# Attention block on one core: row maxima half an image ahead from high halves in triples, one stack buffer, a ring of 8, work placed by position

### Which function is being tuned?

```python
x_tok = transpose(x.reshape(B, C, H * W), (0, 2, 1))
res = layernorm(x_tok, norm_w, norm_b)
q, k, v = (einsum('bsc,hcd->bshd', res, W) + b for W, b in (Q, K, V))
attn = softmax(einsum('bshd,bthd->bhst', q, k) / sqrt(C), axis=-1)
o = einsum('bshd,hdc->bsc', einsum('bhst,bthd->bshd', attn, v), O_W) + O_b + x_tok
m = gelu(layernorm(o, ln2_w, ln2_b) @ W1.T + b1, approximate=False) @ W2.T + b2
out = m + o
```

### What was edited?

- The products for the maxima use the high halves alone, 32 rows each at the partition offset of their head; consecutive products are of different heads. They come in groups of three with one semaphore step for the group, and one reduction takes the group. In the prologue, groups of three alternate with groups of two in the banks of `scores_t`.
- The row maxima, the first layer norm, and the query and key products lie half an image (maxima) or one image (the others) ahead, where it was one and two images.
- There is one buffer for each stack where there were two; a half's stack is loaded when the exponentials of its last use are done.
- The ring of exponentials has 8 places in place of 4. `scores_t` has 2 banks in place of 3, `scores_q` 3 in place of 2.
- All side work, additions on GpSimd and value products included, is placed by (slot, position) in one `PLAN`; both square sums of the first layer norm are made on GpSimd, one image's worth each step. The value products lie at planned places, no longer two slots behind at the end of each slot.
- The hardware loops are unrolled.

```diff
-RING = 4
-BANKS_T = 3
+RING = 8
+BANKS_T = 2
+BANKS_Q = 3
+GROUP = 3
+MAX_AT = ((60, 118), (0, 54))
...
-SCHEDULE = {
-    0: ["V0", "V1"], 1: ["SUM3", "NM1"], 2: ["V2"], 3: ["V3"], 4: ["MEAN1_0", "MEAN1_1"], 5: ["O0"], 6: ["O1"],
-    8: ["VAR1_0"], 9: ["SUM0", "VAR1_1"], 10: ["O2"], 11: ["O3"], 12: ["QK0"], 13: ["QK1"], 14: ["MEAN2_0", "MEAN2_1"],
...
+PLAN = {
+    (0, 1): ["PV0", "PM1_0", "PM1_1"], (1, 2): ["SUM3", "MEAN1_0"], (1, 3): ["ADD0_1", "SQ1_0", "DIV3", "PV1"],
+    (2, 3): ["MEAN1_1", "PV2", "ADD0_2"], (3, 0): ["PS1_0"], (3, 3): ["SQ1_1", "PS1_1", "PV3", "PV4"],
+    (4, 0): ["ADD0_3"], (4, 1): ["O0"], (4, 3): ["VAR1_0", "ADD0_4"], (5, 1): ["PM2_0", "NORM1_0", "ADD0_5", "O1"],
+    (5, 2): ["NORM1_1"], (5, 3): ["VAR1_1", "PV5", "ZHI_0", "ZLO_0"], (6, 1): ["ADD0_6", "O2", "ZLO_1"],
+    (7, 0): ["PV6", "ZHI_1", "O3"], (7, 3): ["PM2_1", "PV7"], (8, 1): ["QK0"], (8, 2): ["SUM0"], (9, 0): ["PV8"],
+    (9, 3): ["PV9", "DIV0"], (10, 1): ["QK1", "PV10"], (10, 3): ["ADD1_1"], (11, 0): ["QK2", "ADD1_2"],
+    (11, 2): ["QK3"], (11, 3): ["ADD1_3"], (12, 1): ["SQ2_0", "MEAN2_0", "PV11"], (12, 2): ["ADD1_4"],
+    (12, 3): ["MEAN2_1", "PV12"], (13, 2): ["JOIN1", "PS2_0", "ADD1_5"], (14, 0): ["PS2_1"], (14, 1): ["PV13"],
+    (14, 2): ["SQ2_1"], (14, 3): ["PV14", "NM1", "ADD1_6"], (15, 0): ["V_0"], (15, 1): ["V_1"], (15, 3): ["PV15"],
+    (16, 2): ["V_2"], (17, 1): ["PV16", "SUM1", "ADD2_1"], (17, 3): ["PV17", "DIV1"], (18, 2): ["V_3", "ADD2_2"],
+    (18, 3): ["VAR2_0"], (19, 0): ["PV18", "ADD2_3", "NORM2_0"], (19, 1): ["VAR2_1"], (19, 3): ["PV19", "NORM2_1"],
+    (20, 1): ["W1_0", "ADD2_4"], (20, 3): ["W1_1"], (21, 1): ["W1_2", "ADD2_5"], (21, 3): ["PV20", "PV21"],
+    (22, 2): ["ADD2_6"], (22, 3): ["W1_3", "GELU"], (23, 0): ["QK4"], (23, 1): ["PV22", "PV23", "W2_0"],
+    (24, 0): ["QK5"], (25, 1): ["PV24", "DIV2", "SUM2"], (25, 3): ["PV25"], (26, 0): ["W2_1"], (26, 2): ["ADD3_1"],
+    (26, 3): ["ADD3_2", "ADD3_3", "W2_2"], (27, 0): ["PV26", "PV27", "ADD3_4"], (27, 2): ["W2_3"], (28, 0): ["QK6"],
+    (28, 2): ["PV28"], (28, 3): ["PV29"], (29, 2): ["ADD3_5"], (30, 0): ["JOIN0"], (30, 1): ["PV30", "NM0"],
+    (30, 3): ["PV31"], (31, 0): ["ADD3_6"], (31, 1): ["QK7"],
 }
...
+PRODUCTS = ("V_", "VAR", "QK", "MEAN", "O", "W1", "W2", "SUM", "NM")
+LN1 = ["MEAN1_0", "MEAN1_1", "VAR1_0", "VAR1_1"]
+PROLOGUE = LN1 + [f"QK{i}" for i in range(8)] + [f"V_{i}" for i in range(4)] + ["NM0"]
+PROLOGUE_AT = {2: ["QK4"], 4: ["QK5"], 6: ["QK6"], 8: ["QK7"], 10: ["V_0"], 12: ["V_1"], 14: ["V_2"], 16: ["V_3"]}
...
+    HALF_UNITS = A_UNITS // GROUPS
+    positions = [(s, j) for s in range(SLOTS) for j in range(COL_TILES)]
+    max_groups, group_at = [], {}
+    def add_group(size, banks, where):
+        first = sum(n for _, n, _ in max_groups)
+        group_at.setdefault(where, []).append(len(max_groups))
+        max_groups.append((first, size, banks))
+    for half_image in range(B * GROUPS):
+        begin, end = MAX_AT[half_image % GROUPS]
+        i = 0
+        while i < HALF_UNITS:
+            banks = "qt"[len(max_groups) % 2] if half_image == 0 else "q"
+            size = min({"q": GROUP, "t": BANKS_T}[banks], HALF_UNITS - i)
+            slot, at = divmod(begin + i * (end - begin) // HALF_UNITS, COL_TILES)
+            step_of = (half_image - 1) // GROUPS
+            add_group(size, banks, "prologue" if half_image == 0 else (SLOTS * step_of + slot, at))
+            i += size
+    def groups_before(k):
+        banks = max_groups[k][2]
+        return 1 + max((m for m in range(k) if max_groups[m][2] == banks), default=-1)
+    def groups_with(tile):
+        return 1 + next(k for k, (first, n, _) in enumerate(max_groups) if first + n > tile)
...
-        q_stack = [sb(f"q_stack{i}", [P, HEADS, T], F16) for i in range(2)]
-        k_stack = [sb(f"k_stack{i}", [P, HEADS, T], F16) for i in range(2)]
+        q_stack = sb("q_stack", [P, HEADS, T], F16)
+        k_stack = sb("k_stack", [P, HEADS, T], F16)
...
+        def max_of(i):
+            row, j = divmod(i, COL_TILES)
+            g, row = divmod(row, KT * HALVES)
+            return g, j, row // HALVES, row % HALVES
...
-            def stack(n, par, g, split):
-                wait_used(sp, *split)
+            def stack(n, g):
+                wait_used(sp, *[aux(n - 1, f"QK{4 * g + i}") for i in (2, 3)])
+                if n:
+                    sp.wait_ge(exp_ready, COL_TILES * (SLOTS * (n - 1) + SLOTS // GROUPS * (g + 1)))
...
+                if has(b, "attend"):
+                    stack(b, 1)
+                if b + 2 < B:
+                    load_image(b + 2)
+                if has(b, "attend"):
+                    load_shift(1, aux(b, "NM1"))
                 if has(b, "next"):
-                    stack(b + 1, 1 - par, 1, [aux(b, "V1")])
-                if has(b, "attend"):
-                    load_shift(par, 1, aux(b, "NM1"))
-                if not isinstance(b, int) or b + 3 < B:
-                    load_image(b + 3, b)
-                if has(b, "next"):
-                    load_shift(1 - par, 0, aux(b, "NM0"))
-                if has(b, "ln1"):
-                    stack(b + 2, par, 0, split(b, 0) + [aux(b, "NM0")])
+                    stack(b + 1, 0)
                 if has(b, "mlp"):
                     for h in range(HALVES):
                         wait_used(sp, *[aux(b, f"W2_{2 * h + k}") for k in range(KB)])
                         sp.dma_start(img_out[b - 1][:, :, half[h]], y[:, :, half[h]]).then_inc(out_stored, 16)
-            step(0, 0)
-            with sp.Fori(1, B - 4, 2) as b:
-                step(b, 1)
-                step(b + 1, 0)
-            for b in range(B - 3, B + 1):
+                if has(b, "next"):
+                    load_shift(0, aux(b, "NM0"))
...
+                for s, j in positions:
+                    for task in planned(b, s, j):
+                        if task.startswith("ZLO"):
+                            z_lo(b, int(task[-1]))
+                        elif task.startswith(("PM", "PS")):
+                            add_pair(pool, nc.gpsimd.tensor_tensor, b, "mean" if task[1] == "M" else "square",
+                                     int(task[2]), int(task[-1]))
+                        elif task.startswith("ADD") and has(b, "next"):
+                            add_tile(pool, nc.gpsimd.tensor_tensor, b, int(task[3]), int(task[5]))
...
-            def take_max(n, i):
-                dve.wait_ge(scores_q_ready, A_UNITS * n + i + 1)
-                nc.vector.tensor_reduce(maxima[:, i // HALVES, i % HALVES:i % HALVES + 1], max_bank(n, i)[0],
-                                        AX.X, ALU.max).then_inc(max_ready, 1)
+            def take_max(k):
+                first, n, banks = max_groups[k]
+                at = first % A_UNITS
+                dve.wait_ge(scores_q_ready, k + 1)
+                nc.vector.tensor_reduce(maxima[:, at:at + n], {"q": scores_q, "t": scores_t}[banks][:, 0:n, :], AX.X,
+                                        ALU.max).then_inc(max_ready, 1)
...
-            def scores_for_max(n, par, i):
-                h, t, kh = i // (KT * HALVES), i // HALVES % KT, i % HALVES
-                if i % (A_UNITS // GROUPS) == 0:
-                    pe.wait_ge(stack_loaded[h // COL_TILES], 16 * STACK_DMAS * (n + 1))
-                bank, ring = max_bank(n, i)
-                at_least(pe, max_ready, A_UNITS // GROUPS * (GROUPS * n) + i + 1 - ring)
-                mm(bank, q_stack[par][0:STACK, h, t * P:(t + 1) * P], k_stack[par][0:STACK, h, half[kh]], True, True
-                   ).then_inc(scores_q_ready, 1)
+                return b + {"tail": -1, "mlp": -1, "attend": 0, "next": 1}[part_of(task)]
+            def scores_for_max(k):
+                first, size, banks = max_groups[k]
+                n, i = divmod(first + size - 1, A_UNITS)
+                pe.wait_ge(hi_ready, 8 * n + 4 * (i // HALF_UNITS) + 4)
+                at_least(pe, max_ready, groups_before(k))
+                for m in range(size):
+                    g, j, t, kh = max_of((first + m) % A_UNITS)
+                    last = mm({"q": scores_q, "t": scores_t}[banks][:, m, :], parts[0][0][cols[j], g, t * P:(t + 1) * P],
+                              parts[1][0][cols[j], g, half[kh]], True, True)
+                last.then_inc(scores_q_ready, 1)
...
-                if s == j == 0 and is_first(b):
-                    pe.wait_ge(shift_unit_ready, 2)
+                if s == j == 0 and b == 0:
+                    pe.wait_ge(shift_unit_ready, 1)
                 if s % (SLOTS // GROUPS) == 0 and j == 0:
+                    pe.wait_ge(stack_loaded[g], 16 * STACK_DMAS * (b + 1))
                     pe.wait_ge(shift_loaded[g], 16 * (b + 1))
                 i = COL_TILES * s + j
                 before = i - BANKS_T
                 if before < 0:
                     before = max(m for m in range(-BANKS_T, 0) if (COL_TILES * SLOTS + m) % BANKS_T == i % BANKS_T)
```

(96 more changed lines are left out.)

244 lines of the change are left out of this document (76 added, 168 removed), and 3 rows, old and new, of the table SCHEDULE.

### What does the profiler show before the change?

The page is one execution under the profiler, slowest core; times in us unless marked ns, Lnnn a source line. Parts: engine busy times, 40 slices in busy tenths (PEclk is TensorE's granted clock), DMA queues, the critical chain, the costliest instruction groups (busy, mean ns, idle before and its releaser), DMA issues.

```text
span 2560.0 us, 40656 instructions
## 1 busy us (share of the span) xinstructions
PE 2383.2 (93%) x11856; PEld 811.5 (32%) x11856; DVE 1834.4 (72%) x2827; ACT 1536.4 (60%) x2657; POOL 1842.6 (72%) x503
## 2 busy tenths in 40 slices
PE   5778999999999999999999999999999999999997
PEld 3222233333333333333333332333333333332222
DVE  4876777777767777777777767777776777767664
ACT  2244566656666666666666666666666666666674
POOL 4156697788878778787877868777887977788500
PEclk8889999999999999999999999999999999999999
DMA  3200211111111121111111110111211011110001
GB/s 82 69 23 17 54 30 28 57 42 59 39 42 37 26 60 42 59 34 36 50 26 59 42 56 22 33 50 42 60 42 49 27 34 50 26 59 1 34 1 50
DMA packets 65807, 105.36 MB, mean 41 GB/s; under 512 B 23856, under 2 KB 24624, under 8 KB 65584
## 3 DMA queue, kind: packets, MB, share of 16 engines
q1 hardware_dynamic: 65584, 102.57, 14.2%
HBM read 35.14 MB, written 16.78 MB: 20 GB/s over the span
## 4 chain that ended last, share of the span: by engine, by line
PE 77%; DVE 7%; issue 5%; ACT 5%; POOL 4%; SPq 1%; DMA 0%; DVEq 0%; POOLq 0%; ACTq 0%
PE aux_ps L754 29%; PE scores_q L754 17%; PE pv L754 16%; PE scores_t L754 14%; DVE maxima L612 5%; POOL exp_sum L337 3%; ACT expo L538 2%; POOL z_lo L431 1%; ACT L575 1%; ACT L543 1%; ACT z L469 1%; SPq L358 1%; DVE k_lo L606 1%; ACT hidden L543 0%; DVE pair_sum L323 0%
## 5 line engine op out<-in xcount | busy, mean ns | idle before, releaser
L612 DVE TENSOR_REDUCE maxima<-scores_q 128x1 f32<-128x512 f32 x2010 | 1323.3, 686 | 499.7 <-PE scores_q L754 492.0
L538 ACT ACTIVATE expo<-scores_t 128x512 f32<-128x512 f32 x2048 | 1113.6, 596 | 659.1 <-PE scores_t L754 654.9
L337 POOL TENSOR_TENSOR exp_sum<-exp_sum,expo 128x2048 f32<-128x2048 f32 x300 | 1367.3, 4558 | 78.8 <-ACT expo L538 59.1
L754 PE MATMUL scores_q<-k_stack,q_stack 96*128 96x512 f16 x2010 | 777.1, 387 | 46.3 <-DVE maxima L612 31.1
L754 PE MATMUL scores_t<-q_stack,k_stack 97*128 97x512 f16 x2048 | 700.1, 383 | 36.5 <-ACT expo L538 33.4
L337 POOL TENSOR_TENSOR exp_sum<-expo 128x2048 f32<-128x2048 f32 x60 | 271.8, 4531 | 441.1 <-ACT expo L538 441.1
L754 PE MATMUL pv<-expo,v_tok 128*32 128x512 f32 x4096 | 549.4, 609 | 0.0
L754 PEld LDWEIGHTS scores_q<-k_stack,q_stack 96*128 96x128 f16 x2010 | 194.5, 97 | 784.2 <-DVE maxima L612 494.8
L754 PEld LDWEIGHTS scores_t<-q_stack,k_stack 97*128 97x128 f16 x2048 | 199.3, 99 | 281.4 <-ACT expo L538 101.6
L754 PEld LDWEIGHTS pv<-expo,v_tok 128*32 128x32 f32 x4096 | 81.0, 108 | 229.3 <-issue 177.8
L754 PE MATMUL aux_ps<-pair_sum,mean_ones 128*128 128x512 f32 x256 | 136.6, 618 | 15.9 <-POOL pair_sum L323 15.9
(11 more groups left out here) (92 smaller groups left out, 1927.1 us busy)
## 6 DMA issues: line engine op xcount, KB each, us to landing
x<-in_x_dram SPq DMA_DIRECT2D x16, 1024.0 KB, 4.8
q_stack<-q_hi SPq DMA_DIRECT2D x256, 64.0 KB, 2.0
k_stack<-k_hi SPq DMA_DIRECT2D x256, 64.0 KB, 2.0
y<-in_x_dram SPq DMA_DIRECT2D x16, 1024.0 KB, 5.0
out_dram<-y SPq DMA_DIRECT2D x32, 512.0 KB, 2.8
k_stack<-k_lo SPq DMA_DIRECT2D x128, 64.0 KB, 2.0
q_stack<-q_lo SPq DMA_DIRECT2D x128, 64.0 KB, 2.0
expo<-in_L_conv_W_dram SPq DMA_DIRECT2D x2, 256.0 KB, 4.0
```

Of the source, the lines that this page charges most:

```text
L337: add(exp_sum[:], first, expo[:, t % RING], ALU.add).then_inc(tiles_added, 1)
L538: nc.scalar.activation(expo[:, s % RING, j, :], scores_t[:, (COL_TILES * s + j) % BANKS_T, :], ACT.Exp, scale=SCALE).then_inc(exp_ready, 1)
L612: nc.vector.tensor_reduce(maxima[:, i // HALVES, i % HALVES:i % HALVES + 1], max_bank(n, i)[0], AX.X, ALU.max).then_inc(max_ready, 1)
L754: return nc.tensor.matmul(dst, lhs, rhs, start=start, stop=stop, skip_group_check=True)
```

### How fast was the old version?

| what | before |
|---|---|
| median of 3 runs | 2564.56 us (2563.52 to 2567.43) |
| the profiled execution: its own time, its span | 2561.83 us, 2560.0 us |
| busy over the span | TensorE 2383.2 us (93%), GpSimd 1842.6 (72%), VectorE 1834.4 (72%), ScalarE 1536.4 (60%) |
| busy in the stretch 1000 to 1150 us | TensorE 144.39, GpSimd 120.93, VectorE 110.49, ScalarE 95.70 us |
| granted TensorE clock in that stretch | 1.00 |
| first and last join of the maxima | 114.5 us, 2408.4 us |
| the chain that ended last | TensorE 77%, VectorE 7%, issue 5%, ScalarE 5%, GpSimd 4% |

### Did it help?

The edit saved 2.8% of the run time.

The changed kernel takes 2494.57 us (median of 4 runs, 2493.95 to 2495.72) against 2565.57 us for the kernel before (median of 4 runs too): a ratio of 0.9724, 95% interval 0.9707 to 0.9741, so 71 us or 2.8% faster. The prediction was 2215 us, with a range of 2130 to 2350.

A forecast was written before the change was run, and what follows sets the result against it. TensorE was taken as the bound, GpSimd next. Start 105 us, fifteen images at 131 (1965), last image about 115 and tail 35 summed to 2220; the prediction was 2215 us, range 2130 to 2350.

The forecast's parts named there:

- The bound: Steady part before the change: TensorE bounds it, busy 144.4 us of 149.9 per image, with GpSimd second at 120.9.
- What a triple costs: TensorE's row maxima: if row slices overlap, 128 products per image, about 27 us, become 43 groups of 0.22, about 9.
- the period as the largest engine's work with "some waits left": Steady period: what TensorE (126 us) and GpSimd (123.5) allow, with some waits left, 131 us per image.
- The two banks: Exponentials' scores: two banks in place of three give some of the gain back; no size was given.
- The ring of 8: Ring of exponentials: should absorb part of GpSimd's waits; no size was given.
- the estimate of 1.7: VectorE's row maxima: 128 reductions of 0.686 us become 43 of about 1.7, 88 us to 73 per image.
- The ends: Outside the steady part: start from about 115 to 105 us, one layer norm less; last image about 115, tail 35.
- The slow case: Row slices don't overlap, two banks delay exponentials: slot 4.7 to 5 us, fifteen images at 160, about 2650; slower had 0.04.

### Why was the prediction wrong?

Faster was right; the time was missed by 280 us (2215 predicted, 2494.57 measured), with the range's end 145 us too low. The main cause of the small gain: in the steady part, the fourteen images between the first and the last, TensorE's work fell by about 12.3 us per image, and its waits for other engines rose by about 10.8 (both estimates from the distances between starts), so the time per image only fell from 150.1 to 148.6 us. What the change gained came mostly from outside the steady part: 29.7 us at the start and 47.0 in the first image, against 20.7 in fourteen steady images and a loss of 29.6 in the last.

**The bound.** The prediction took TensorE (144.4 us busy in 150) as the bound and GpSimd (120.9) as next. TensorE was the bound before: its waits were some 7.6 us per image. That was right for the kernel before.

**What a triple costs.** The row maxima's products went from three on the full array to a triple of 32-row products on three slices of it. Products of 32 rows on different partition slices overlap, as the prediction read from the value products on column slices: their starts lie 0.003 us apart. The Trainium skill, "TensorE: Matmul & The Clock Gate", in the section on packing small matmuls, has such products start within 4 ns; the trace agrees. But the term was mis-sized. A triple was put at 0.22 us; with the spacing to its neighbours it adds about 0.42, since every step from the full array to slices or back takes 0.31 to 0.32 us where two full products lie 0.22 apart. So the forecast's 43 triples (the kernel has 42 and 2 single products) cost about 18 us per image, not 9, and save 10 where 18 were counted. In all TensorE's work came to 130.2 us per image, where 126 were forecast. The Trainium skill, "TensorEngine Tiling (Array Packing)", Key Properties, has a change of the tiling mode drain the engine; the 0.10 us that each change adds to the spacing are in keeping with that, though no run shows the drain itself. The rows of before showed it as well: the value products on column slices started 0.31 us after a score, and the prediction did not use that.

**The step that failed: the period as the largest engine's work with "some waits left".** It gave 131 us, where 148.6 were measured; over fourteen images that is 246 us, nearly the whole miss. The prediction had TensorE at 126 us of work and GpSimd at 123.5, which leaves 5 us of waits for TensorE, without a reason for their size. The waits were 18.4 us. So of the 17.6 us missed per image about 13.4 are waits and 4.2 are work. Each engine goes through its queue in a fixed order with work of all kinds in it, and TensorE stops at whichever of three others is not ready: ScalarE, which has to empty one of now two banks; VectorE, which has to reduce a triple before the one set of three banks is free again; and GpSimd, whose additions must be done before the sums are multiplied. The waits for ScalarE and VectorE are the ones that rose; the one for GpSimd did not, but it holds the kernel as soon as the others shrink. With three banks for the exponentials' scores and nothing else the period was 147.6 us, with half of every reduction left out 147.1, with half of every addition on GpSimd left out 146.9, with the banks and the half reductions together 146.8: each wait taken away let the next one show, and in the last of these runs TensorE's work rose by 3 us besides, at a lower granted clock (0.977 in place of 0.990). With all three cut at once it was 136.6 us and the kernel took 2276.7 us, inside the range that was forecast; that kernel leaves out part of the work, so it shows the cause and is no way to that time. On that kernel, a single full product in place of each group of slices gave 109.8 us; on the changed kernel the same edit gave 25 us. So TensorE's own work alone had stopped being what sets the period, and what it saved was mostly waited away. Whole reductions with the other two waits cut were not run, so what they hold by themselves stays open.

**The two banks.** The exponentials' scores had two banks in place of three, and the prediction had them "give some back", without a price. With half reductions and half additions, a third bank takes the period from 142.3 to 136.6 us, 5.7 us per image; alone it takes 1.0 us.

**The ring of 8.** The longer ring of exponentials was to absorb part of GpSimd's waits. GpSimd was busy 1684.1 us of 2101.6 in the steady part before (80%) and 1714.2 of 2080.9 after (82%), so its idle time only went from 29.8 to 26.2 us per image. No run changed the ring alone, so its own effect stays open.

**VectorE.** A reduction of 1536 elements took 1.755 us in the steady images (the page's mean of 1.708 mixes in single ones of 0.69), against the estimate of 1.7; the forecast's own terms, three times 0.533 and 0.15, add up to 1.75, and with half of every reduction left out the single ones took 0.425 us in place of 0.692, which bears the 0.533 out. This size was right, but VectorE was not slack for TensorE: the idle time before the maxima's products that its reductions end went from 31.1 to 90.0 us.

**The ends.** The start went from 118.1 to 88.4 us (forecast 115 to 105), the first image from 188.7 to 141.7 (forecast at 131 as any other, without a look at its 192 maxima in place of 128 in the kernel before). These two gains, 76.7 us, are larger than the whole gain of 71. By the traces they come from work that is no longer done there: only one layer norm before the attention, and 42 triples and 2 single reductions on VectorE in the first image, 75 us, in place of 192 reductions, 122 us. The last image with its tail was put at 150 us, as it was before (151.6); it took 181.2, since half an image of maxima now lies in it (21 triples, 36.9 us) beside the additions that VectorE does there in GpSimd's place (55.5 us). No run changed the ends by themselves; that these items alone make the differences is read from the two traces, not shown.

The slow case that the prediction named, slices that do not overlap and a slot (a 32nd of an image) of 5 us, did not come about: the slices did overlap, and a slot took 4.6 us.

### What carries over to other kernels?

Work taken off the busiest engine comes out of the time only up to the next engine that it waits for, and in fixed queues several such waits hide each other: before counting on a gain, go through each hand-over of the busiest engine (banks free, buffers read, sums ready) and ask how much room each has. A wait that shows little gain when it alone is taken away is not shown to be harmless; take the candidates away together and then put back one. Read the granted clock of each such run beside its period, since it can hide part of a gain. Small products packed onto slices of the array should be priced with the spacing to their neighbours on both sides, and put next to others of the same slicing.

### What was not expected of the hardware?

A step between the full array and slices of it costs about 0.10 us each way: 0.31 to 0.32 us between starts in place of 0.22 from a full product to row or column slices and from row slices back, and 0.545 in place of 0.453 us from a group of four value products on column slices back to a full one. GpSimd had 0% of the chain of waits in the changed kernel, and yet 25 us came from halving its additions: the profile calls the wait before the products on its sums "issue" (15.6 us, 0 with short additions), which hid it.
